# One ring of three PSUM banks for transposed scores, maxima and turned output in causal attention

### What does this kernel compute?

```python
qk = jnp.einsum('bhse,bhte->bhst', q, k) * scale
mask = jnp.triu(jnp.full((Sv, Sv), -jnp.inf, dtype=qk.dtype), k=1)
attn = jax.nn.softmax(qk + mask, axis=-1)
sa = jnp.einsum('bhst,bhte->bhse', attn, v).reshape(Bv, Sv, -1)
```

### What was edited?

Before, the transposed scores had two banks (`st`) and the rows of maxima and the turned output shared a third (`misc`). After, the three banks are one ring: in a quad the 16 units of transposed scores, the rows of maxima (at unit 6) and the turned output (at unit 15) take 18 places, one after the other. The waits ahead of each place follow from who held that bank last. The bursts with V move from units 2, 5, 8, 11 to 1, 4, 7, 10, ScalarE's copy of their result from unit 13 to 11, and VectorE's division from unit 1 to unit 0 of the next quad. TensorE's wait for that division (`o_done`) moves from unit 6 to unit 2. The count of instructions stays.

```diff
@@ -744,9 +744,10 @@
 
     with ExitStack() as c:
         s = Scope(nc, c, "sa")
-        NSC, NST, DEPTH = 4, 2, NS * HD
+        NSC, DEPTH = 4, NS * HD
         QU = QUAD * TT
-        PV_AT, LAST = (2, 5, 8, 11), 4
+        PV_AT, LAST = (1, 4, 7, 10), 3
+        MAX_AT, KEEP_AT = 6, 11
         NC = 3
         qs = s.sb("qs", [DEPTH + NC, NQUAD, QUAD, S], BF16)
         ks = s.sb("ks", [DEPTH + NC, NQUAD, QUAD, S], BF16)
@@ -762,9 +763,9 @@
         rsum = s.sb("rsum", [P, TT, QUAD])
         o = s.sb("o", [P, 2, QUAD * TT, HD])
         sc = s.ps("sc", [P, NSC, S])
-        st = s.ps("st", [P, NST, S])
+        RING = 3
+        ring = s.ps("ring", [P, RING, S])
         acc = s.ps("acc", [P, S])
-        misc = s.ps("misc", [P, S])
         q_in, k_in, v_in = ([s.sem(f"{n}{i}") for i in range(NQUAD)] for n in ("q_in", "k_in", "v_in"))
         o_out = [s.sem(f"o_out{i}") for i in range(2)]
         (ones_done, later_0, later_done, sc_done, neg_done, m_step, mparts_done, mp_done, mrow_done, m_in, st_done,
@@ -782,8 +783,16 @@
                 emit(eng, 0, range(UNITS), True)
                 with eng.Fori(1, B) as b:
                     emit(eng, b, range(UNITS), False)
-                emit(eng, B - 1, range(UNITS, UNITS + LAST * QU), False)
+                emit(eng, B - 1, range(UNITS, UNITS + (LAST + 1) * QU), False)
             return run
+
+        def place_of(jj):
+
+            return (jj + (jj >= MAX_AT)) % RING
+
+        assert (QU + 2) % RING == 0
+        st = [ring[:, place_of(jj)] for jj in range(QU)]
+        max_rows, turned_o = ring[:, MAX_AT % RING], ring[:, (QU + 1) % RING]
 
         def lagging(q, n, first):
 
@@ -918,13 +927,13 @@
                         nc.tensor.matmul(sc[:, j % NSC, 0:W], qs[0:DEPTH, q, h, t * P:(t + 1) * P],
                                          ks[0:DEPTH, q, h, 0:W], start=True, stop=True).then_inc(sc_done, 1)
                     mq = lagging(q, 1, first)
-                    if jj == 6 and mq is not None:
+                    if jj == MAX_AT and mq is not None:
 
                         pe.wait_ge(mparts_done, b * NQUAD + mq + 1)
-                        if not (first and q < LAST):
-                            pe.wait_ge(o_done, b * NQUAD + q - LAST + 1)
+                        if not (first and q < 2):
+                            pe.wait_ge(exp_done, b * UNITS + (q - 2) * QU + MAX_AT - RING + 1)
                         for t_ in range(TT):
-                            last = nc.tensor.matmul(misc[0:NC * QUAD, t_ * P:(t_ + 1) * P],
+                            last = nc.tensor.matmul(max_rows[0:NC * QUAD, t_ * P:(t_ + 1) * P],
                                                     mparts[:, t_].rearrange("p c h -> p (c h)"), k["identb"][:],
                                                     start=True, stop=True)
                         last.then_inc(mp_done, 1)
@@ -935,15 +944,26 @@
                             if first and i == 0:
                                 pe.wait_ge(later_done, 2)
                             pe.wait_ge(m_in, (b * NQUAD + iq + 1) * (16 * NC))
-                        if not (first and i < NST):
-                            pe.wait_ge(exp_done, b * UNITS + i - NST + 1)
+
+                            pe.wait_ge(mrow_done, b * NQUAD + min(q - 1, NQUAD))
+
+                        if jj == RING - 1:
+                            if not (first and q <= LAST):
+                                pe.wait_ge(o_done, b * NQUAD + q - LAST)
+                        elif jj == MAX_AT + RING - 1:
+                            if q <= NQUAD:
+                                pe.wait_ge(mrow_done, b * NQUAD + q)
+                        else:
+                            back = 2 if jj < RING - 1 or MAX_AT <= jj < MAX_AT + RING - 1 else 3
+                            if not (first and i < back):
+                                pe.wait_ge(exp_done, b * UNITS + i - back + 1)
                         keys = ks[:, iq % NQUAD, h, kt * P:(kt + 1) * P]
                         diag, rest = slice(kt * P, (kt + 1) * P), slice((kt + 1) * P, S)
-                        nc.tensor.matmul(st[:, i % NST, diag], k["identb"][:], later[:], start=True, stop=False)
-                        last = nc.tensor.matmul(st[:, i % NST, diag], keys, qs[:, iq % NQUAD, h, diag],
+                        nc.tensor.matmul(st[jj][:, diag], k["identb"][:], later[:], start=True, stop=False)
+                        last = nc.tensor.matmul(st[jj][:, diag], keys, qs[:, iq % NQUAD, h, diag],
                                                 start=False, stop=True)
                         if kt < TT - 1:
-                            last = nc.tensor.matmul(st[:, i % NST, rest], keys, qs[:, iq % NQUAD, h, rest],
+                            last = nc.tensor.matmul(st[jj][:, rest], keys, qs[:, iq % NQUAD, h, rest],
                                                     start=True, stop=True)
                         last.then_inc(st_done, 1)
                     pq = lagging(q, 3, first)
@@ -960,13 +980,14 @@
                                                     stop=kt == TT - 1, tile_position=(0, 32 * h))
                         if kt == TT - 1:
                             last.then_inc(pv_done, 1)
-                    if jj == 15 and pq is not None:
+                    if jj == QU - 1 and pq is not None:
                         pe.wait_ge(oT_done, b * NQUAD + pq + 1)
-                        pe.wait_ge(mrow_done, b * NQUAD + min(q, NQUAD))
+                        if q - 2 < NQUAD:
+                            pe.wait_ge(exp_done, b * UNITS + (q - 2) * QU + QU - RING + 1)
                         if not (first and pq == 0):
                             pe.wait_ge(o_done, b * NQUAD + pq)
                         for t_ in range(TT):
-                            last = nc.tensor.transpose(misc[:, t_ * P:(t_ + 1) * P], oT[:, t_ * P:(t_ + 1) * P],
+                            last = nc.tensor.transpose(turned_o[:, t_ * P:(t_ + 1) * P], oT[:, t_ * P:(t_ + 1) * P],
                                                        k["ident"][:])
                         last.then_inc(oturned, 1)
 
@@ -985,12 +1006,12 @@
                                                        in1=k["causal"][:, t, 0:W], scale=-1.0, scalar=HUGE,
                                                        op0=ALU.add, op1=ALU.min, accum_out=nmax[:, q, m:m + 1]
                                                        ).then_inc(neg_done, 1)
-                    pq = lagging(q, LAST, first)
-                    if jj == 1 and pq is not None:
+                    pq = lagging(q, LAST + 1, first)
+                    if jj == 0 and pq is not None:
 
                         dve.wait_ge(oturned, b * NQUAD + pq + 1)
                         dve.wait_ge(o_free, b * NQUAD + pq + 1)
-                        ov = misc[:].rearrange("p (n e) -> p n e", e=32)
+                        ov = turned_o.rearrange("p (n e) -> p n e", e=32)
                         nc.vector.reciprocal(rsum[:].rearrange("p t h -> p (t h)"), ov[:, :, HD]).then_inc(rsum_done, 1)
                         dve.wait_ge(rsum_done, b * NQUAD + pq + 1)
                         by = rsum[:].rearrange("p t (h o) -> p (t h) o", o=1).broadcast_to([P, TT * QUAD, HD])
@@ -1004,21 +1025,21 @@
                 for j in js:
                     q, jj = j // QU, j % QU
                     mq = lagging(q, 1, first)
-                    if jj == 7 and mq is not None:
+                    if jj == MAX_AT + 1 and mq is not None:
                         act.wait_ge(mp_done, b * NQUAD + mq + 1)
                         if not (first and mq == 0):
                             act.wait_ge(m_in, (b * NQUAD + mq) * (16 * NC))
-                        nc.scalar.copy(mrow[:], misc[0:NC * QUAD]).then_inc(mrow_done, 1)
+                        nc.scalar.copy(mrow[:], max_rows[0:NC * QUAD]).then_inc(mrow_done, 1)
                     i = j - 2 * QU
                     if not (first and i < 0) and i < UNITS:
                         iq, h, kt = i // QU, i % QU // TT, i % TT
                         if i % QU == 0 and not (first and iq < 2):
                             act.wait_ge(pv_done, b * NQUAD + iq - 1)
                         act.wait_ge(st_done, b * UNITS + i + 1)
-                        nc.scalar.activation(pT[:, iq % 2, h, kt, kt * P:S], st[:, i % NST, kt * P:S],
+                        nc.scalar.activation(pT[:, iq % 2, h, kt, kt * P:S], st[jj][:, kt * P:S],
                                              ACT.Exp).then_inc(exp_done, 1)
                     pq = lagging(q, 3, first)
-                    if jj == 13 and pq is not None:
+                    if jj == KEEP_AT and pq is not None:
                         act.wait_ge(pv_done, b * NQUAD + pq + 1)
                         if not (first and pq == 0):
                             act.wait_ge(oturned, b * NQUAD + pq)
```

### What does the profiler show before the change?

The page is one execution under the profiler, slowest core; times in us unless marked ns, Lnnn a source line. Parts: engine busy times, 40 slices in busy tenths (PEclk is TensorE's granted clock), DMA queues, the critical chain, the costliest instruction groups (busy, mean ns, idle before and its releaser), DMA issues. The chain is left out here.

```text
span 2091.3 us, 40005 instructions
## 1 busy us (share of the span) xinstructions
PE 1737.8 (83%) x10124; PEld 1019.3 (49%) x10125; DVE 1362.3 (65%) x3896; ACT 1035.1 (49%) x2062; POOL 540.5 (26%) x700
## 2 busy tenths in 40 slices
PE   5774499999967895988998998968649699999987
PEld 3442244444434563555555555547525355555544
DVE  3554477777714555888888887845354488888845
ACT  0222266666643545988888888943412122222221
POOL 0001212211214230211221121125337322222066
PEclk9886599999988997999999999989869899999999
DMA  4999445555434654233233324337612111111165
GB/s 131 208 212 206 102 89 99 99 91 95 86 98 157 205 191 129 59 85 89 59 92 93 93 60 93 73 102 255 214 54 67 55 55 55 55 56 56 42 218 154
DMA packets 427896, 231.73 MB, mean 111 GB/s; under 512 B 286820, under 2 KB 401900, under 8 KB 427756
## 3 DMA queue, kind: packets, MB, share of 16 engines
q1 hardware_dynamic: 406452, 162.23, 32.4%
q0 software_dynamic: 21376, 68.70, 11.1%
HBM read 150.69 MB, written 79.76 MB: 110 GB/s over the span
## 5 line engine op out<-in xcount | busy, mean ns | idle before, releaser
L676 DVE CUSTOM_DVE_ANT_0 xa_neg<-xa_sc,kx_bias 128x512 f32<-128x512 f32 x512 | 342.8, 687 | 104.8 <-PE xa_sc L629 95.7
L723 ACT ACTIVATE xa_prob<-xa_neg,xa_nmax 128x512 f32<-128x512 f32 x512 | 356.8, 722 | 70.9 <-DVE xa_nmax L676 69.6
L639 PE MATMUL xa_ptp<-k_ident,xa_prob 128*128 128x128 f32 x2048 | 313.6, 276 | 0.9 <-ACT xa_prob L723 0.6
L984 DVE CUSTOM_DVE_ANT_0 sa_neg<-sa_sc,kf_causal 128x128 f32<-128x128 f32 (+3 forms) x512 | 232.5, 488 | 70.5 <-PE sa_sc L918 63.3
L1018 ACT ACTIVATE sa_pT<-sa_st 128x512 f32<-128x512 f32 (+3 forms) x512 | 204.5, 439 | 132.2 <-PE sa_st L946 92.9
L639 PEld LDWEIGHTS xa_ptp<-k_ident,xa_prob 128*128 128x128 f32 x2048 | 243.7, 142 | 46.1 <-issue 3.6
L2016 PE MATMUL ex_hp<-xk_w,ex_xgT 128*128 x576 | 261.4, 597 | 0.0
L629 PE MATMUL xa_sc<-xa_ks,xa_qs 96*128 96x512 bf16 x512 | 200.1, 391 | 61.0 <-DVE xa_nmax L676 35.9
L709 ACT COPY xa_pT<-xa_ptp 128x512 f32<-128x512 f32 x320 | 183.1, 573 | 0.0
L918 PE MATMUL sa_sc<-sa_ks,sa_qs 96*128 96x128 bf16 (+3 forms) x512 | 154.3, 314 | 19.4 <-DMA sa_ks<-scratch_parts 17.8
L2016 PEld LDWEIGHTS ex_hp<-xk_w,ex_xgT 128*128 128x128 f32 x576 | 104.8, 192 | 104.7 <-issue 104.7
(11 more groups left out here) (242 smaller groups left out, 2933.4 us busy)
## 6 DMA issues: line engine op xcount, KB each, us to landing
scratch_qkv<-ps_qkv SPq DMA_DIRECT2D x32, 384.0 KB, 3.5
scratch_parts<-ps_parts POOLq DMA_DIRECT2D x32, 384.0 KB, 3.5
scratch_parts<-pc_parts POOLq DMA_DIRECT2D x32, 384.0 KB, 2.7
scratch_ys<-ex_ysb SPq DMA_DIRECT2D x72, 128.0 KB, 1.7
ps_src<-scratch_qkv SPq DMA_DIRECT2D x128, 64.0 KB, 3.3
kx_mask<-in_mask_Bx1xSxS_ik_dram SPq DMA_DIRECT2D x8, 1024.0 KB
rt_raw<-in_L_ffn_w_dram SPq DMA_DIRECT2D x16, 512.0 KB
sa_qs<-scratch_parts SPq DMA_DIRECT2D x32, 192.0 KB, 2.9
```

The lines of the kernel that those rows point to most:

```text
L639: last = nc.tensor.transpose(ptp[:, i % NPT, kt * P:(kt + 1) * P], prob[:, i % NP_, kt * P:(kt + 1) * P], k["ident"][:])
L676: nc.vector.tensor_tensor_reduce(out=neg[:, j % NA], in0=sc[:, j % NSC], in1=bias[:, t], scale=-1.0, scalar=HUGE, op0=ALU.add, op1=ALU.min ...
L723: nc.scalar.activation(prob[:, j % NP_], neg[:, j % NA], ACT.Exp, bias=nmax[:, j % NM:j % NM + 1], scale=-1.0).then_inc(prob_done, 1)
L984: nc.vector.tensor_tensor_reduce(out=neg[:, j % NSC, 0:W], in0=sc[:, j % NSC, 0:W], in1=k["causal"][:, t, 0:W], scale=-1.0, scalar=HUGE, o ...
```

### What were the times without the change?

| | before |
|---|---|
| median of 3 runs | 2092.48 us (2092.03 to 2097.98) |
| the profiled execution's own time | 2092.86 us |
| its span | 2091.3 us |
| TensorE busy in the span | 1737.8 us (83%) |
| VectorE busy in the span | 1362.3 us (65%) |
| ScalarE busy in the span | 1035.1 us (49%) |
| the stage's transposed scores, first to last | 249.2 to 599.4 us |
| TensorE, VectorE, ScalarE busy in 400 to 450 us | 46.74, 34.89, 31.67 us |
| granted TensorE clock in 400 to 450 us | 1.00 |

### What did the forecast say?

The prediction took a once-a-quad loop through four engines, including the last scan, GpSimd's store and VectorE's division, as the bound. Losing 1.5 us and regaining 0.4 a quad gave +1.1 over 27 quads, about +30: 2122 us, range 2100 to 2140.

### Faster or slower?

Slower: a run takes 1.6% more time than it did.

| | before | after |
|---|---|---|
| median | 2094.22 us (4 runs, 2092.03 to 2097.98) | 2128.94 us (4 runs, 2125.53 to 2129.63) |
| ratio to before | | 1.0161 (95% interval 1.014 to 1.0181) |
| the profiled execution's span | 2091.3 us | 2128.0 us |
| end of the last exponential of the stage | 600.3 us | 632.6 us |
| from there to the end of the span | 1491.0 us | 1495.5 us |

The change costs 34.7 us by the medians. In the two profiled executions 32.3 us are there when the stage ends. The code behind the stage is the same in every kernel here, and in the seven profiled executions of this document it took 1491.0 to 1501.2 us, so the 4.5 us between the two columns in the last line say nothing of the change.

What follows compares the result with a forecast made beforehand.

Steps and rivals of the forecast that it cites:

- The division can't come sooner, and TensorE waits for it at unit 2: At a quad's start: GpSimd's chain hangs on the last scan, so unit 2 starts about 3.8 us after the scan.
- a way to an unchanged time: At the quad's end: GpSimd's part shrinks as VectorE idles longer, so time stays near the old one; chance of same 0.09.
- Unit 3 starts 1.4 to 1.7 us later: At unit 3 of each quad: start about 4.1 us after the scan, 1.7 us later, or 1.4 where GpSimd issues faster.
- The quad before is paced by a loop through the last scan, GpSimd, the store and the division: In the stage's steady part: no engine is full; this loop through four engines sets the pace, 11.03 us a quad.
- The third bank and the new places give back 0.4 us a quad: Between unit 3 and the last scan: little of the exponential waits is on the loop, so 0.4 us a quad returns.
- the sum of +30 us: Over the stage: a net loss of 1.1 us a quad over 27 quads, about +30 us, giving 2122 us.
- the direction: For the whole kernel: the change makes it slower, chance 0.78.
- The rival named ahead of the run: In TensorE's loads: all 2.3 us a quad of exponential waits recovered against 1.5 lost, giving 2070 us; chance of faster 0.13.

### Why was the prediction right about the outcome, and where its steps failed?

The main cause of the 34.7 us is one wait: TensorE may not write the third transposed-scores bank of a quad (unit 2) before VectorE has divided the turned output that lies in it, and VectorE can't divide before GpSimd has split the last quad's maxima and gone on to a store. Of the 34.0 us by which the 28 quads with a division are longer, 15 to 16 come from TensorE's clock, which falls behind that wait in 11 of 28 quads. With four output buffers in place of two, and nothing else changed, the kernel after fell from 2128.94 to 2064.91 us, to 0.985 of the kernel before.

Point by point:

- *The division can't come sooner, and TensorE waits for it at unit 2.* Right. Its reciprocal starts 3.06 us after the last scan, before the change 3.07. TensorE waits 1.90 us there in that quad, and 42.5 us in 27 quads by its matmuls' idle time. GpSimd's part did not shrink, as a way to an unchanged time had it: in the mean of the 26 quads that wait for it, the reciprocal starts 2.82 us after the last scan, before 2.83.
- *Unit 3 starts 1.4 to 1.7 us later.* Right for the quad that it was read from, 1.65 us (4.01 after, 2.36 before), but that one is near the long end: the mean is 1.33 us over the 26 quads that wait for the store, and 1.21 over all 28 (2.44 to 3.66), where the sum took 1.5.
- *The quad before is paced by a loop through the last scan, GpSimd, the store and the division.* Wrong. With four output buffers the kernel before divides 1.6 us sooner and takes 2098.61 us, the same (1.0004, 0.9988 to 1.002), with quads of 11.10 us both times. The trace had said so: the first two quads with a division, before the output buffers run out, were as long as the others (11.10 and 11.02 us). VectorE's wait for an output buffer, 44.7 us in all, was real and cost nothing; the change put it on the path. What paced the quad before instead is not shown outright; TensorE's waits for exponentials are the nearest, as they are what the ring took away.
- *The third bank and the new places give back 0.4 us a quad.* Mis-sized. From unit 3 to unit 15 a quad at the full clock takes 6.51 us in place of 7.39, so 0.88 us come back, of which 0.30 are lost again because the last scan ends later behind unit 15 (1.57 us, before 1.27); 0.58 are left. With the store's wait out of the way in both kernels the quad is 0.96 us shorter (10.14, before 11.10), so that is what ring and places together are worth.
- *Nothing was said of the clock.* This is the term that was missing. Behind the new idle time TensorE's granted clock fell to 0.50, its level of 1.2 GHz, in 11 of the 28 quads. Those quads take 13.42 us; from unit 3 to unit 7 they need 3.98 us, the others 2.65. By unit 15 it is 7.99 against 6.51, or 1.48 us in each of 11, some 16 us. With seven matmuls put in the gap, whose results nobody uses, no low stretch came in the 28 quads, and the 26 that wait took 11.91 us in place of 12.48, 14.9 us in all. The Trainium skill (TensorE: Matmul & The Clock Gate, "Loop structure matters more than you think") warns of a loop with a long wait, there for a DMA, ahead of the matmuls in each turn, which then run slowly. The trace agrees, with a wait for VectorE in place of the DMA: the burst behind it took 1.51 us in place of 0.85.

So it was by luck that the sum of +30 us came near the measured +34.7, as two errors met: the loss at unit 3 less what came back is 1.21 less 0.58, or 0.63 us a quad at the full clock (17.7 us over 28 quads), where 1.5 less 0.4, or 1.1, were forecast; and the clock, which was not forecast, added 16.3 us (11 quads times 1.48). Together they make 34.0 us, and the stage's 28 quads are 34.0 us longer. The wait at unit 2 and the direction were no luck.

The rival named ahead of the run, that TensorE wins back all its waits for exponentials and the kernel takes 2070 us, had a real part in it: those waits fell from 71.5 to 18.8 us. But the kernel came to such a time, 2064.91 us, only once the store's wait was gone.

Of the two halves of the change, the moved places alone gave 2100.18 us (1.0015, 1.0002 to 1.0029) on the old banks. On the new ring, with the old places, the kernel took 2210.68 us, and then the first burst with V also stands behind the wait, and the low clock comes in every quad. The ring brought the wait; the earlier bursts softened it. How the 0.96 us divide between them was not run. The two quads that need not wait for the store allow an estimate: the places alone make them 0.3 us shorter (10.79 and 10.74 us against 11.10 and 11.02), and ring and places together 0.8 and 1.0 (10.29 and 10.02), so the third bank would have the larger part.

### What carries over to other kernels?

Before a bank is shared by more users, follow the last release of each of them to its root, through other engines too. A wait that costs nothing today (VectorE's 44.7 us for an output buffer) can cost time once a busier engine is made to wait for its result (42.5 us of TensorE's idle time here); and whether it costs anything today is read best from the turns that happen not to have it. When a change makes TensorE stand idle in each turn of a loop, look at the granted clock behind the gap as well as at the gap, and first look for a buffer that takes the wait away: here 2 KB more in each partition turned 1.6% slower into 1.5% faster.

### What did the runs show of the hardware that was not expected?

- Idle times of TensorE of 1.6 to 2.0 us, once in about 12 us, were enough to bring the granted clock to 0.50 behind them in 11 of 28 quads. Yet in seven other quads of the same kernel it did not fall behind idle times of 1.57 to 1.80 us. In the kernel with the ring and the old places it fell in each quad, in most behind 1.6 to 2.6 us of idle time ahead of unit 2's transposed scores, but in the first two behind only 0.92 us. So the length of this one gap does not tell in which quads it falls, and the traces show no rule that does.
- Behind the fall the bf16 scores over 512 columns took 0.61 us (0.38 at the full clock) and the burst over 512 columns 1.94 us (1.06). The Trainium skill (TensorE: Matmul & The Clock Gate, "What's actually happening") has two levels of the clock, 1.2 and 2.4 GHz; the stretches here that lie within one level read 0.50 and 1.00, which agrees.
- Seven matmuls of 512 columns (1.67 us) in that gap cost about 0.1 us where TensorE would have stood idle (11.91 us a quad; the 15 quads of the kernel after with the wait and no low stretch took 11.80 in the mean) and kept the clock at 1.00. In the two quads without the wait they cost 3.1 us.
